# Eight buffers instead of four for the expert tiles of a mixture-of-experts stage, and final sums formed in place

## The edit

`x_in` and `y_out` get eight buffers each (NB) in place of four, and SyncE loads seven tiles ahead of the current one in place of three. The semaphores of landed loads and landed scatters stay four (FLY): with that, a load also waits until the load four tiles before has landed, and a scatter until the scatter four tiles before has. A load and a write of `y_out` wait for the scatter eight tiles before in place of four. The tiles `fin` are gone; the back works in place in `y2`, and one wait of `back_sum` is gone with them.

```diff
-        NB = 4
+        NB = 8
+        FLY = 4
...
-        fin = [sb(f"fin{i}", [P, T, D]) for i in range(2)]
...
-        x_landed = [sem(f"x_landed{i}") for i in range(NB)]
+        x_landed = [sem(f"x_landed{i}") for i in range(FLY)]
...
-        y_landed = [sem(f"y_landed{i}") for i in range(NB)]
+        y_landed = [sem(f"y_landed{i}") for i in range(FLY)]
...
+                if n >= FLY:
+                    sp.wait_ge(x_landed[n % FLY], 16 * (n // FLY))
                 if n >= NB:
-                    sp.wait_ge(y_landed[n % NB], 16 * J * (n // NB))
+                    sp.wait_ge(y_landed[n % FLY], 16 * J * ((n - NB) // FLY + 1))
...
             def scatter(n):
                 pool.wait_ge(y_ready, n + 1)
+                if n >= FLY:
+                    pool.wait_ge(y_landed[n % FLY], 16 * J * (n // FLY))
...
             def take_y(n):
                 dve.wait_ge(y_made, n + 1)
                 if n >= NB:
-                    dve.wait_ge(y_landed[n % NB], 16 * J * (n // NB))
+                    dve.wait_ge(y_landed[n % FLY], 16 * J * ((n - NB) // FLY + 1))
...
             def back_sum(v):
                 k = v % 2
                 dve.wait_ge(pair_in[v % UH], 32 * (v // UH + 1))
-                wait_from(dve, res_ready, v - 1)
                 dve.wait_ge(base_ready, v + 1)
-                chain.did(dve.tensor_tensor(fin[k][:, :, :], y2(v), yk[v % UH][:, :, 0, :], ALU.add))
-                chain.settle()
-                chain.did(dve.tensor_tensor(fin[k][:, :, :], fin[k][:, :, :], yk[v % UH][:, :, 1, :], ALU.add))
-                chain.settle()
-                measure(lambda j: fin[k][:, j, :], back_stats[k])
+                chain.did(dve.tensor_tensor(y2(v), y2(v), yk[v % UH][:, :, 0, :], ALU.add))
+                chain.settle()
+                chain.did(dve.tensor_tensor(y2(v), y2(v), yk[v % UH][:, :, 1, :], ALU.add))
+                chain.settle()
+                measure(lambda j: y2(v)[:, j, :], back_stats[k])
```

More of the change, by code:

```diff
@@ L1841, in load_tile @@
                              slots_d[h][bass.ds(row, 1), :, :, :].rearrange("n p j w -> p (n j) w")).then_inc(
-                                 x_landed[n % NB], 16)
+                                 x_landed[n % FLY], 16)
             def load_pairs(v):
                 h = v // UH
-                for i in range(NB):
-                    sp.wait_ge(y_landed[i], 16 * J * len(range(i, (h + 1) * TPH, NB)))
+                for i in range(FLY):
+                    sp.wait_ge(y_landed[i], 16 * J * len(range(i, (h + 1) * TPH, FLY)))
                 wait_from(sp, res_ready, v - UH + 1)
@@ L1937, in scatter @@
                         y_out[n % NB][:, j, :], None, bounds_check=2 * B * L - 1,
-                        oob_is_err=False).then_inc(y_landed[n % NB], 16)
+                        oob_is_err=False).then_inc(y_landed[n % FLY], 16)
             for step in range(OPENING):
@@ L2164, in back_sum @@
                 dve.wait_ge(pair_in[v % UH], 32 * (v // UH + 1))
-                wait_from(dve, res_ready, v - 1)
                 dve.wait_ge(base_ready, v + 1)
-                chain.did(dve.tensor_tensor(fin[k][:, :, :], y2(v), yk[v % UH][:, :, 0, :], ALU.add))
+                chain.did(dve.tensor_tensor(y2(v), y2(v), yk[v % UH][:, :, 0, :], ALU.add))
                 chain.settle()
-                chain.did(dve.tensor_tensor(fin[k][:, :, :], fin[k][:, :, :], yk[v % UH][:, :, 1, :], ALU.add))
+                chain.did(dve.tensor_tensor(y2(v), y2(v), yk[v % UH][:, :, 1, :], ALU.add))
                 chain.settle()
-                measure(lambda j: fin[k][:, j, :], back_stats[k])
+                measure(lambda j: y2(v)[:, j, :], back_stats[k])
             def back_norm(v):
                 k = v % 2
-                scale(lambda j: fin[k][:, j, :], lambda j: fin[k][:, j, :], back_stats[k], 2 * v + 1)
-                chain.did(dve.tensor_tensor(fin[k][:, :, :], fin[k][:, :, :], per_row(vecs[:, 3, :]), ALU.mult))
+                scale(lambda j: y2(v)[:, j, :], lambda j: y2(v)[:, j, :], back_stats[k], 2 * v + 1)
+                chain.did(dve.tensor_tensor(y2(v), y2(v), per_row(vecs[:, 3, :]), ALU.mult))
                 chain.settle()
-                chain.did(dve.tensor_tensor(fin[k][:, :, :], fin[k][:, :, :], per_row(vecs[:, 4, :]), ALU.add))
+                chain.did(dve.tensor_tensor(y2(v), y2(v), per_row(vecs[:, 4, :]), ALU.add))
                 chain.settle()
-                measure(lambda j: fin[k][:, j, :], back_stats[k])
+                measure(lambda j: y2(v)[:, j, :], back_stats[k])
             def back_output(v):
                 k = v % 2
-                scale(lambda j: fin[k][:, j, :], lambda j: fin[k][:, j, :], back_stats[k], 2 * v + 2)
-                dve.tensor_tensor(xmid[v % UH][:, :, :], fin[k][:, :, :], xmid[v % UH][:, :, :], ALU.add).then_inc(res_ready, 1)
+                scale(lambda j: y2(v)[:, j, :], lambda j: y2(v)[:, j, :], back_stats[k], 2 * v + 2)
+                dve.tensor_tensor(xmid[v % UH][:, :, :], y2(v), xmid[v % UH][:, :, :], ALU.add).then_inc(res_ready, 1)
                 dve.wait_ge(res_ready, v + 1)
@@ L2381, in turn @@
                 wait_from(pe, xlo_ready, n)
-                pe.wait_ge(x_landed[n % NB], 16 * (n // NB + 1))
+                pe.wait_ge(x_landed[n % FLY], 16 * (n // FLY + 1))
                 for j in range(J):
```

## What the kernel has to compute

```python
x = x + layernorm(attn(layernorm(x)))
x = x + layernorm(ffn(layernorm(x)))

def ffn(x, ...):
    ...                                    # full attention, 16 heads of 8
    x1 = layernorm(x + attn_out, g1, be1)
    gate_probs = softmax(x1 @ Wg + bg)
    topk_p, topk_i = top_k(gate_probs, 2)
    topk_p = topk_p / sum(topk_p)
    comb = sum(one_hot(topk_i, E) * topk_p[..., None], axis=-2)
    h = gelu(einsum('bsd,edf->bsef', x1, W1) + b1)
    y = einsum('bsef,efd->bsed', h, W2) + b2
    moe_out = einsum('bse,bsed->bsd', comb, y)
    return layernorm(x1 + moe_out, g2, be2)
```

## Where the time went without the edit

| what | value |
|---|---|
| median of 3 runs | 2333.35 us (2328.13 to 2335.19) |
| the profiled execution's own time | 2324.64 us |
| its span in the trace | 2322.8 us |
| TensorE busy | 1813.6 us, 78% of the span |
| VectorE busy | 1608.2 us, 69% |
| ScalarE busy | 1105.0 us, 48% |
| GpSimd busy | 765.4 us, 33% |
| granted TensorE clock, mean over the span | 0.873 |
| scatter of results, L1934, GpSimd | 92 of 1108 ns; idle before them 205.4 us, 187.5 of it released by VectorE's y_out |
| transpose of loaded tiles, L2384, TensorE | 92 of 335 ns; idle before them 164.0 us, 163.0 of it released by the DMA of x_in |
| 2273 to 2323 us | TensorE busy 0 us, VectorE 35.01 us |

### One profiled run, no edit

The page is one execution under the profiler, slowest core; times in us unless marked ns, Lnnn a source line. Parts: engine busy times, 40 slices in busy tenths (PEclk is TensorE's granted clock), DMA queues, the critical chain, the costliest instruction groups (busy, mean ns, idle before and its releaser), DMA issues. The chain is left out here.

```text
span 2322.8 us, 31573 instructions
## 1 busy us (share of the span) xinstructions
PE 1813.6 (78%) x10272; PEld 964.2 (42%) x10318; DVE 1608.2 (69%) x3518; ACT 1105.0 (48%) x2148; POOL 765.4 (33%) x771
## 2 busy tenths in 40 slices
PE   6658998999999975638999999999999617655661
PEld 3225444544554434413333333333333317555661
DVE  3468889898989934838888888888886324431556
ACT  2214444454544540105777777777777304422440
POOL 0006688787787780130000000000000254543331
PEclk9759999899999987857999999999999658776785
DMA  6753624527263005641000100010000211111222
GB/s 190 229 151 77 126 58 108 107 56 159 51 142 74 15 15 180 248 175 39 24 24 29 42 24 24 25 45 24 24 24 1 68 51 36 44 42 41 70 63 73
DMA packets 123101, 174.06 MB, mean 75 GB/s; under 512 B 17735, under 2 KB 87853, under 8 KB 122560
## 3 DMA queue, kind: packets, MB, share of 16 engines
q1 hardware_dynamic: 81536, 144.72, 21.1%
q10 hardware_dynamic: 36416, 18.90, 4.6%
q0 software_dynamic: 4992, 8.48, 1.1%
HBM read 89.58 MB, written 83.72 MB: 75 GB/s over the span
## 5 line engine op out<-in xcount | busy, mean ns | idle before, releaser
L1277 DVE TENSOR_REDUCE f_part_max<-f_ps_m 128x2 f32<-128x1024 f32 x512 | 602.2, 1220 | 148.2 <-PE f_ps_m L1165 145.6
L1257 ACT ACTIVATE f_probs<-f_ps_s 128x512 f32<-128x512 f32 x1024 | 529.1, 603 | 183.0 <-PE f_ps_s L1194 183.0
L905 ACT ACTIVATE a_probs<-a_ps_s 128x512 f32<-128x512 f32 (+1 forms) x608 | 317.1, 575 | 356.7 <-PE a_ps_s L768 150.4
L628 POOL TENSOR_TENSOR a_sums<-a_sums,a_probs 128x512 f32<-128x512 f32 (+3 forms) x384 | 375.4, 1011 | 3.0 <-ACT a_probs L905 2.8
L1194 PE MATMUL f_ps_s<-f_q,f_k 64*128 64x512 f32 x1024 | 353.7, 473 | 10.4 <-ACT f_probs L1257 6.9
L722 PE MATMUL a_ps_w<-a_one,a_many 96*128 96x512 f32 (+3 forms) x768 | 269.6, 409 | 54.9 <-DVE a_part_max L934 21.5
L1194 PEld LDWEIGHTS f_ps_s<-f_q,f_k 64*128 64x128 f32 x1024 | 142.0, 185 | 337.5 <-ACT f_probs L1257 258.1
L768 PE MATMUL a_ps_s<-a_many,a_one 97*128 97x512 f32 (+1 forms) x608 | 268.1, 463 | 7.6 <-ACT a_probs L905 4.1
L1207 PE MATMUL f_ps_o<-f_probs,f_v 128*32 128x512 f32 x2048 | 273.4, 606 | 0.0
L1892 POOL IOTA e_rows<- 128x32 int32 x2 | 0.3, 186 | 783.4 <-POOLq L1052 783.4
L929 DVE CUSTOM_DVE_ANT_0 a_masked<-a_ps_w,strip_q 128x384 f32<-128x384 f32 (+3 forms) x512 | 224.5, 485 | 37.7 <-PE a_ps_w L722 37.4
(11 more groups left out here) (231 smaller groups left out, 2221.5 us busy)
## 6 DMA issues: line engine op xcount, KB each, us to landing
slots<-blank ACTq DMA_DIRECT2D x4, 4615.0 KB, 34.7
a_many<-q1h SPq DMA_DIRECT2D x32, 512.0 KB, 6.7
q1h<-q_hi SPq DMA_DIRECT2D x16, 512.0 KB, 2.7
q1l<-q_lo SPq DMA_DIRECT2D x16, 512.0 KB, 3.9
a_many<-q1l SPq DMA_DIRECT2D x16, 512.0 KB, 8.9
y<-a_y SPq DMA_DIRECT2D x32, 256.0 KB, 2.1
m_y<-y SPq DMA_DIRECT2D x4, 2048.0 KB, 8.0
v<-m_v_ext SPq DMA_DIRECT2D x4, 2048.0 KB, 8.3
```

The source lines that it names most:

```text
L628: eng.tensor_tensor(sums[:, ch, j, lo:HALF], so_far[:, lo:HALF], probs[:, k % NP, j, lo:HALF], ALU.add).then_inc(done, 1)
L905: nc.scalar.activation(probs[:, k % NP, heads, cols], ps_s[:, m % NS, 0:nh * (cols.stop - cols.start)].rearrange("p (j n) -> p j n", j=nh) ...
L1257: nc.scalar.activation(probs[:, n % NP, j, :], ps_s[:, m % NS, :], ACT.Exp, scale=scale).then_inc(exp_done, 1)
L1277: dve.reduce_max(part_max[:, h % 2, i, 2 * pair:2 * pair + 2, kk], ps_m[:, place["max", u] % NW, :, :], AX.X).then_inc(max_taken, 1)
```

## Expected

The prediction took the expert loop to be bound by a ring of four buffers, not an engine. Idle time of 43, 15, 13 and 10 us plus 12 us of clock made 93 us: 2240 us, 8 times in 10 between 2212 and 2278.

## Timing with the edit

Faster: a run takes 4.6% less time than it did.

The kernel after takes 2224.66 us, median of 4 runs (2215.89 to 2229.4), against 2332.65 us before: a ratio of 0.9535, 95% interval 0.9502 to 0.9568, or 108 us less. The profiled executions span 2223.2 and 2322.8 us.

What follows compares the result with a forecast made beforehand.

Steps and rivals of the forecast that it cites:

- a ring through load, products and scatter: Expert loop: tile n+4's load waits for tile n's scatter; one turn brings two tiles in 13.5 us.
- The sums in place cost the same: VectorE's back: it computes the same sums, in place, at the same cost; no gain or loss counted.
- The clock: TensorE in the loop: a denser TensorE is granted more than 0.73 to 0.82; 12 us allowed on 239 us busy.
- Of 54 us of idle in the second half, 43 come back: TensorE, 2102 to 2273 us: of 54 us idle, 43 are given back; VectorE's norms in line keep the rest.
- VectorE's norms: Second half, 2102 to 2273 us: VectorE's norms in line keep what remains of 54 us TensorE idle after 43.
- At the change of halves 10 us: First load still waits for the sends, but loads of tiles 20 to 22 no longer wait for scatters: 10 us.
- The three terms of the first half: TensorE idle time given back: 15 us from 2015 to 2035, 13 from 1906 to 2015, 10 at the change of halves.
- the earlier sending stretch: 2015 to 2035 us, GpSimd sends rows, TensorE busy only 4.7 of 20 us; loaded tiles bridge that: 15 us.
- the steps ahead of it: 1906 to 2015 us: TensorE idles 26 us, half of it loads, half gating; 13 us given back.
- The strongest counter-case: Loop: VectorE, through gating and norms, sets the pace, clock stays low; about 2330 us; chance within 0.3% 0.04.

## Afterwards

### Why the prediction was right, and where a step of it was off

The prediction was 2240 us with a range of 2212 to 2278; the time is 2224.66 us. Direction and main mechanism were right: with four buffers the loop was bound by a ring through load, products and scatter, and more buffers took it off the path. The gain was 108 us where 93 were forecast. That the total came so near is in part luck, as terms too low and terms too high offset each other.

- **The main cause.** Before, a tile could only be loaded when the scatter of the tile four places earlier had landed, and that scatter hung on the tile loaded two places earlier. This ring brought two tiles in 13.4 to 16.8 us (14.3 on average over the second half), though TensorE, once the ring is gone, takes an unhindered tile in 3.4 us, and 4.4 us of busy time per tile with all that stands between (204.1 us for 46). With eight buffers TensorE's waits for loads, apart from the wait for the very first tile, fell from 122.1 to 27.4 us. Five buffers alone take the kernel to 2243.5 us, which is about 90 of the 108 us, and leave 60.9 us of these waits; six take it to 2232.1 us. A gain in proportion to the added buffers would have given 2305 us with five. With eight buffers and the loads only three tiles ahead in the program, as before, the kernel took 2232.2 us, so some 100 of the 108 us need no longer distance there.
- **"The sums in place cost the same": right.** With them and four buffers the kernel took 2332.75 us, a ratio of 0.9995 (0.9973 to 1.0017).
- **What the prediction did not tell apart.** It spoke of eight buffers of both kinds. With eight for the loaded tiles and four for the results the kernel took 2225.09 us, as good as the full change. So the loaded tile closes the ring: in the program the scatter reads its targets from it.
- **The clock: mis-sized.** The prediction allowed 12 us for a higher granted clock. TensorE's busy time in the loop fell by 34.5 us (238.65 to 204.10), with the clock going from 0.76 and 0.78 in the two halves to 0.84 and 0.88. That is 22.5 us more than allowed, more than the whole shortfall (103.9 us came out of the loop where 93 were forecast), and it covered a term that was too high, below. The Trainium skill, "TensorE: Matmul & The Clock Gate", section "What's actually happening", says that the default state is throttled and that activity releases the throttle; the trace agrees, as the clock rose where idle time between the products went. The clock is not the main cause: filler products that raised it to 0.85 and 0.90 with four buffers, and made the output products as short as after the change (95.6 us in all, against 96.4), gave 10.5 us, net of what the filler cost. Even if it had cost its full time in every step without a wait for a load, a free rise would be worth about 32 of the 108 us, an estimate.
- **"Of 54 us of idle in the second half, 43 come back": too high.** Idle time there fell from 52.7 to 22.1 us, by 30.6. In place of the ring of loads came a round of four tiles in 21.8 us, which runs through the back of the first half: VectorE waits for pairs and residual rows (15.1 us in four waits), the next tile's split stands behind that, and TensorE waits 16.1 us for split tiles. The prediction had counted VectorE's norms, not that their input is fetched in the same program order as the tiles. Putting the loads later in that order took these waits away and gave others: TensorE then waited for loads three times more, 9.4 us, the round stayed at 21.5 to 21.8 us, and the kernel took 2232.2 us. What sets the round's length stays open.
- **"At the change of halves 10 us": wrong.** TensorE's stop there grew from 21.6 to 25.7 us. With the tiles coming faster, the scatters of six tiles pile up behind GpSimd's first stretch of sending rows to `slots`, run back to back from 2012.3 to 2028.3 us, and only then do the rows go out on which the second half waits. TensorE ran dry 0.9 us before this sending began (2027.7 and 2028.6 us); before the change it ran dry 5.9 us after the sending began (2083.4 and 2077.4 us). And for tiles 20 to 22, whose loads were to give the 10 us, TensorE had waited 3.2 us in all. The end of that on GpSimd after the change:

```profile
2024.27 1.09 POOL L1938 DMA_INDIRECT pairs<-e_y_out,e_x_in  x1 [0.30 <-issue]
2025.67 0.98 POOL L1938 DMA_INDIRECT pairs<-e_y_out,e_x_in  x1 [0.31 <-issue]
2026.96 1.37 POOL L1938 DMA_INDIRECT pairs<-e_y_out,e_x_in  x1 [0.30 <-issue]
2028.63 1.29 POOL L1911 DMA_INDIRECT slots<-e_rows,e_slot  x1 [0.30 <-issue]
```

- **The three terms of the first half (15 us for the earlier sending stretch, 13 for the steps ahead of it, 10 for the change of halves) came out in their sum by luck.** Its idle time fell by 38.8 us, from 74.5 to 35.7. The earlier sending stretch was bridged: after its first tile TensorE waits for one load in that half, 1.7 us, where it had waited 50.5 us for thirteen, 20.9 of them in one. So the waits for loads gave 48.8 us, where 15 and 13 were counted. Half of the 26 us of idle time ahead of the stretch was taken for loads, but the nine waits for loads there were 21.3 us; the wait behind the stretch was 20.9 us, of which 15 were counted; and one of 4.2 us between the two stretches had no term. Against that stand the longer stop at the change of halves and some 6 us of new idle time between the products.
- **The strongest counter-case** was that VectorE would set the pace and the waits only change their names. It came true in part of the second half alone, and there at 21.8 us for four tiles, where two turns of the ring had taken 28.6 us on average.

### What to carry to other kernels

When a buffer is freed by the last step of a long chain (here load, products, scatter, landing), divide the time of one turn by the tiles in it, and compare with what the engines need for a tile: the number of buffers that brings the first under the second is enough (here six), and one more than the binding number may bring most of the gain. Look for which of the tiles closes the ring; it can be the one that carries an index and not the one that carries the result. When the ring is gone, look next at the fetches that stand beside it in program order; here they were on the chain that ended last.

### What the runs showed that I had not expected

- Products of the same kernel got 34.5 us shorter as a by-product of fewer waits, a third of the change in the loop; yet about the same clock brought by filler gave a tenth of the gain. There the kernel's own products got 38.5 us shorter (238.65 to 200.1), the filler took 56.5 us, and the loop fell by 14.9 us only (365.8 to 350.9). How much of a shorter product a ring of transfers gives back as waiting, and how much the filler cost, no run separates.
- The scatters' time from issue to landing, over the loop, went from a median of 2.3 us to 2.6 us (longest 4.4 in both) as the mean DMA share in the halves rose from 0.15 and 0.20 to 0.21 and 0.28. "DMA: Bandwidth & Descriptors" of the Trainium skill, section "Latency and other measured facts", has HBM's latency rise with its load. The direction agrees in these two kernels, but with six buffers, at shares of 0.20 and 0.27, the median was 2.3 us again. So no run shows that the load is the cause.
- VectorE's copies of the weights got slower where they ran beside GpSimd's additions and multiplications of the front. Before, the 15 large copies (1024 elements a partition) from 1906 to 2015 us overlapped no such instruction and took 0.68 to 0.74 us. After, six of the 15 from 1906 to 1990 us overlapped one and took 1.58 to 2.18 us, and the others 0.68 or 0.69. Over the loop the large copies went from 31.4 to 38.6 us and the small ones from 19.9 to 23.3. The sums now formed in place kept their time (682 and 692 ns each before, 692 and 691 after). No run isolates the cause, or shows that it cost time.
